# Value products in bursts of four chunks, and one mask load a period earlier, in a fused cross-attention block

## The edit

The value products are issued every fourth unit, four chunks at a time (units 0, 4 and 8), in place of every third unit, three chunks at a time. At the end, chunks 188 and 189 are issued together where it was 186 to 189. The load of the masks of batches 8 to 11 is issued at the end of period -1, right behind that of batches 4 to 7; that of batches 12 to 15 stays at the end of period 0.

```diff
-    NR, NT, NJ, NP_, NB4 = 3, 2, 2, 6, 4
+    NR, NT, NJ, NP_, NB4, BURST = 3, 2, 2, 6, 4, 4
...
-        MASK_LOADS = {(-1): (1,), 0: (2, 3)}
+        MASK_LOADS = {-1: (1, 2), 0: (3,)}
...
                     if n == LAST_GROUP + 1:
-                        for m in range(n - 1 - KC, n):
+                        for m in range((n - 1) // BURST * BURST, n):
                             pv(m)
                     elif LAST_GROUP < n - 1 < UNITS * NB:
                         pv(n - 1)
-                    elif 0 <= n - 1 < LAST_GROUP - 1 and (n - 1) % KC == KC - 1:
-                        for m in range(n - KC, n):
+                    elif 0 <= n - 1 < LAST_GROUP - 1 and n % BURST == 0:
+                        for m in range(n - BURST, n):
                             pv(m)
```

## The program it belongs to

```python
# q = layernorm(x), k = v = ctx_1024, mask is int32 (16, 1, 112, 375)
qh = split_heads(q @ Wq.T + bq)
kh = split_heads(k @ Wq.T + bq)
vh = split_heads(v @ Wq.T + bq)
scores = einsum('bhqd,bhkd->bhqk', qh, kh) / sqrt(16)
scores = where(mask == 0, -1e9, scores)
p_attn = softmax(scores, axis=-1)
a = einsum('bhqk,bhkd->bhqd', p_attn, vh)      # the value products
x = x + tanh(g_xattn[0]) * (merge_heads(a) @ Wo.T + bo)
x = x + tanh(g_ffn[0]) * int8_product(layernorm(x), rhs)
```

## Baseline

| what | before |
|---|---|
| time, median of 3 | 297.19 us |
| the profiled execution: time, span | 297.4 us, 295.6 us |
| PE busy | 273.5 us (93%) |
| DVE, ACT, POOL busy | 232.1, 189.8, 173.8 us |
| o_ps MATMUL (value products) x1512 | 49.8 us busy |
| PE share of the chain that ended last | 63% |
| DVE idle before the penalties of batches 8 to 11, for mask_sb | 4.16 us, until 56.01 us |
| PE waits for row_max of DVE, in total | 3.8 us, 4 times, longest 2.5 us |
| PE waits for m_t in q_stack, in total | 1.7 us, 4 times, longest 0.5 us |
| first m_t to q_stack in the chain: start, time | 30.48, 2.00 us |
| granted PE clock, slices 6 to 10 of 40 (36.9 to 73.9 us), in tenths | 9, 9, 8, 6, 9 |
| DMA rate, slices 5 to 8 (29.6 to 59.1 us) | 201, 183, 127, 232 GB/s |

### Profiler output for the unedited kernel

The page is one execution under the profiler, slowest core; times in us unless marked ns, Lnnn a source line. Parts: engine busy times, 40 slices in busy tenths (PEclk is TensorE's granted clock), DMA queues, the critical chain, the costliest instruction groups (busy, mean ns, idle before and its releaser), DMA issues.

```text
span 295.6 us, 9761 instructions
## 1 busy us (share of the span) xinstructions
PE 273.5 (93%) x3303; PEld 199.5 (67%) x3303; DVE 232.1 (79%) x799; ACT 189.8 (64%) x459; POOL 173.8 (59%) x425
## 2 busy tenths in 40 slices
PE   8597989699999999999999999999999999998882
PEld 7364655466777777777777777777777777666661
DVE  4649675457798989898989898989899888988363
ACT  9634558435767677676767676767676767576610
POOL 2566643333776767676767676767685867534241
PEclk9869999869999999999999999999999999999997
DMA  6767774953445454445545455464635543400001
GB/s 214 178 157 215 201 183 127 232 119 74 129 113 174 118 164 133 142 130 142 143 130 158 129 147 150 118 174 108 190 105 137 158 108 108 135 4 3 17 18 35
DMA packets 37538, 38.61 MB, mean 131 GB/s; under 512 B 17280, under 2 KB 35056, under 8 KB 37488
## 3 DMA queue, kind: packets, MB, share of 16 engines
q1 hardware_dynamic: 37488, 37.97, 48.0%
HBM read 11.57 MB, written 1.84 MB: 45 GB/s over the span
## 4 chain that ended last, share of the span: by engine, by line
PE 63%; issue 9%; DMA 8%; DVE 6%; POOL 6%; SPq 4%; ACT 2%; POOLq 0%; DVEq 0%; ACTq 0%
PE job_ps L365 21%; PE rows_ps L365 12%; PE o_ps L365 11%; PE st_ps L365 10%; PE job_ps L378 4%; DMA q_stack<-m_t 3%; DVE masked_scores L769 3%; DMA mask_sb<-mask_in 2%; SPq L290 2%; DMA bo_row<-bo_in 2%; PE job_ps L406 2%; PE job_ps L399 1%; POOL final L1098 1%; PE job_ps L433 1%; PE job_ps L385 1%
## 5 line engine op out<-in xcount | busy, mean ns | idle before, releaser
L769 DVE CUSTOM_DVE_ANT_0 masked_scores<-rows_ps,penalty 112x375 bf16<-112x375 f32 x256 | 131.3, 543 | 30.8 <-PE rows_ps L365 30.4
L595 ACT ACTIVATE p_t<-st_ps 128x448 f32<-128x448 f32 (+1 forms) x192 | 103.6, 542 | 40.0 <-PE st_ps L365 39.6
L365 PE MATMUL rows_ps<-k_stack,q_stack 96*112 96x375 bf16 x256 | 76.8, 340 | 4.2 <-DVE row_max L769 3.8
L365 PEld LDWEIGHTS st_ps<-q_stack,k_stack 99*128 99x128 bf16 x768 | 57.2, 99 | 23.3 <-issue 4.5
L365 PE MATMUL st_ps<-q_stack,k_stack 99*128 99x112 bf16 x768 | 69.7, 213 | 1.7 <-DMA q_stack<-m_t 0.8
L365 PE MATMUL o_ps<-p_t,v_ones 128*17 128x112 f32 x1512 | 49.8, 263 | 0.0
L365 PE MATMUL job_ps<-ctx_sb,wq_sb 128*128 128x375 f32 x128 | 48.7, 505 | 0.4 <-DVE scale_row L942 0.4
L365 PEld LDWEIGHTS rows_ps<-k_stack,q_stack 96*112 96x112 bf16 x256 | 29.3, 129 | 22.9 <-issue 9.3
L365 PEld LDWEIGHTS o_ps<-p_t,v_ones 128*17 128x17 f32 x1512 | 33.3, 97 | 11.3 <-issue 6.9
L1023 POOL TENSOR_TENSOR k_part<-k_rest,k_part 128x375 bf16<-128x375 f32 x32 | 28.6, 893 | 20.5 <-DVE k_part L778 16.6
L603 ACT ACTIVATE k<-job_ps,bq_sb 128x375 f32<-128x375 f32 x32 | 18.3, 573 | 28.2 <-PE job_ps L365 28.1
(11 more groups left out here) (110 smaller groups left out, 411.3 us busy)
## 6 DMA issues: line engine op xcount, KB each, us to landing
k_stack<-k_part SPq DMA_DIRECT2D x96, 192.0 KB, 2.9
ctx_sb<-ctx_t_in SPq DMA_DIRECT2D x16, 375.0 KB, 3.4
q_stack<-q_part SPq DMA_DIRECT2D x96, 56.0 KB, 2.4
mask_sb<-mask_in SPq DMA_DIRECT2D x4, 656.2 KB, 8.3
x_sb<-x_in SPq DMA_DIRECT2D x8, 224.0 KB, 3.6
out_dram<-final SPq DMA_DIRECT2D x7, 224.0 KB, 3.3
q_stack<-m_t SPq DMA_DIRECT2D x32, 5.2 KB
wq_sb<-wq_t_in SPq DMA_DIRECT2D x1, 256.0 KB, 2.8
```

The costliest lines, as they stand in the source:

```text
L365: return nc.tensor.matmul(out_, lhs_t, rhs, start=start, stop=stop, skip_group_check=True)
L595: nc.scalar.activation(p_t[0:CHUNK[c], n % NP_, :], st_ps[n % NT][0:CHUNK[c], 0:G * S], ACT.Exp).then_inc(s_p, 1)
L769: nc.vector.tensor_tensor_reduce(out=masked_scores[:, r % NR, :], in0=rows_ps[r % NR][0:S, 0:KEYS], in1=penalty[:, b, 0:KEYS], scale=1.0, ...
```

## Forecast, written ahead of the run

TensorE was taken to set the pace: 16 bursts fewer save 2 to 3.2 us, while the masks' 5.8 us is offset by 2.9 and about 2.9 us back. Predicted 294.2 us, between 288.5 and 296.8 us.

## On the chip

Run time went up by 2.4%.

The kernel is slower: 303.76 us (301.99 to 307.09, six runs) against 297.08 us beside it, a ratio of 1.0237 (95% interval 1.0191 to 1.0283). Measured again later on another occasion, the whole change took 301.34 us against 297.04 us, 1.0166 (1.006 to 1.0271). The loss is real in both; the medians differ by 6.7 and 4.3 us. The times are medians of all runs, and the ratios use only the runs within about 1.5% of a kernel's fastest.

The account below looks back on a forecast made before the run.

Parts of the forecast that it names:

- That TensorE sets the pace: From the second batch on TensorE has hardly an idle gap, a batch takes about 15.4 us; the bursts' saving is on its path.
- the slack of the probability tiles: Probability tiles still come free in time: a chunk needs the tile of six chunks earlier, whose burst ends a unit before.
- a second stall from late stack fills: Strongest way to a slower time: a second stall with its own slow stretch, near 299 us; slower by over 0.3%: 0.06.
- The gain of 0.13 to 0.2 us per batch: TensorE, one burst fewer per batch: one entry (0.10 us) and some start-up saved; 16 bursts fewer give 2 to 3.2 us.
- VectorE's stall of 4.16 us for them and the slow stretch behind it: Masks of batches 8 to 11, period 0: TensorE idles 2.55 us, then lower clock until about 63.97 us; 5.8 us in all.
- the new stall for the row maxima: Near 42 us, batch 0's maxima queue behind 672 KB: about 3.4 us, then lower clock; 2.9 and about 2.9 us back.
- the masks' part: Masks loaded a period earlier: 5.8 us saved, 2.9 and about 2.9 us back through a new stall, about nothing in all.

## Review

### Why the prediction was wrong

**The main cause.** The bursts of four make a batch 0.43 us longer, 15.8 in place of 15.37 us, because one of them, in unit 8, stands between the transpose of the row maxima and the output projection. These two are links of a loop that runs once per batch through TensorE, VectorE and GpSimd: variance, GpSimd's scale chain, VectorE's rounding and row maxima, GpSimd's split of the maxima, the transpose, the projection, the next variance. The burst lengthened the link from the transpose to VectorE's use of the projection from 1.99 to 2.74 us. With these value products moved ahead of the transpose, and nothing else changed, the kernel took 296.06 us, where the whole change took 303.76 and, again, 301.34 us, and a batch took 15.33 us. That the loss comes with the bursts and not with the masks is shown by the bursts alone, with the masks loaded as before: 300.51 and, again, 302.09 us, against 296.84 and 297.04 us for the kernel before.

**That TensorE sets the pace, so that all work saved on it is saved time: the step that failed.** It was true of the kernel before, but the loop through the other engines was only 0.3 us behind: freed of its slack it needed about 15.06 us, an estimate from its links, against TensorE's 15.37 us. The burst's 0.75 us made it 15.8 us, so the work saved on TensorE saved no time. The prediction looked for the slack of the probability tiles, for which no wait shows, and not at what the bursts' new places put between two jobs that other engines wait on. The way to a slower time that it did name, a second stall from late stack fills, shows in no trace: TensorE waited for row maxima, never for keys or queries on their way into the stacks. An engine without gaps shows that it is the limit; it does not show how near the next limit is.

**The gain of 0.13 to 0.2 us per batch: mis-sized, and too small.** TensorE's own work fell by about 0.39 us a batch. With GpSimd's subtraction k_rest cut from 375 to 8 columns, which shortens the loop, a batch takes 15.39 us of which 0.41 us is a wait, so 14.98 us of work, where the batch before had 15.37 us and no wait. In the kernel after the change all of it went into waiting, 0.42 us at the transpose and about 0.4 us in two smaller gaps, and the loop's 15.06 us would have left at most 0.31 us of it.

**VectorE's hold-up by GpSimd: not foreseen, and part of the loop before and after.** After, VectorE reaches q_low, its first step of the rounding, which needs the end of GpSimd's scale chain (to_int), just as GpSimd starts k_rest (159.61 and 159.53 us), and the instruction takes 0.97 us, ending 0.15 us after k_rest ends; where no GpSimd instruction is in the way, at the end of the run, it takes 0.35 us. Before, it came 0.5 us into k_rest, took 0.57 us and ended 0.15 us after k_rest as well. So the instruction got longer and the loop did not: k_rest follows to_int at once, and q_low ends 1.01 us after to_int in both kernels. The Trainium skill, page "SBUF — State Buffer", section "SBUF: two separate sides", says that VectorE and GpSimd share a port pair under an exclusive lock: of a GpSimd instruction and a VectorE instruction that runs in a two-port mode, or reads two inputs from SBUF, the one that starts first keeps the pair for the whole instruction and the other fully blocks. The trace of q_low agrees: it ends 0.15 us behind GpSimd's k_rest, however early it started; in which mode it ran no row shows. That the hold-up is a needed part of the loss was shown by cutting k_rest to 8 of 375 columns: q_low and q_round together fell by 0.43 us, the batch to 15.39 us, the kernel to 297.47 us. So the burst's place (0.75 us) is what the change added, and the hold-up (0.43 us of it could be taken away) was there already; without either one the batch is back at about 15.35 us.

A long hold-up is not by itself a loss. The centring instruction takes 1.51 us in ten of the eleven steady batches and 0.35 us in one, and the lap with 0.35 us took 15.78 us where its neighbours took 15.85 and 15.83, since VectorE has spare time at that place (after the short one it waited 0.83 us for row scores). In that one batch rstd, an instruction of GpSimd's scale chain, had started 0.06 us ahead of it:

```profile
155.27 0.55 POOL L1076 TENSOR_TENSOR rstd<-var,minus_half 112x1 f32<-112x1 f32 x1
155.33 0.35 DVE L877 TENSOR_SCALAR centred<-x,mv 112x256 f32<-112x256 f32 x1
```

In the next batch rstd was ahead by the same 0.06 us (171.10 and 171.16) and the centring was held up. The recorded starts alone do not tell which of the two it will be.

**The masks: VectorE's stall of 4.16 us for them and the slow stretch behind it did go, as forecast; the new stall for the row maxima was mis-sized.** The prediction took 672 KB at the rate of the queue for 2.9 to 3.3 us, every time, and the masks' part for nothing. With the mask load alone moved the kernel took 295.11 against 296.84 us, and TensorE waited 0.58 us for the row maxima; in other executions with the same loads ahead it waited up to 4.06 us. The transfer of these maxima took from 4.19 to 7.86 us to land in the five traces with the masks moved, 4.11 us in the kernel before. The granted clock behaved as read: after a wait of 3.52 us the row and score products went at the slower level from 47.7 us on (0.58 in place of 0.36 us for a score product), until about 51 us.

```profile
47.13 0.36 PE L365 MATMUL st_ps<-ident_bf,penalty 112*128 112x448 bf16 x1 [3.52 <-DMA q_stack<-m_t]
47.95 0.58 PE L365 MATMUL st_ps<-q_stack,k_stack 99*128 99x112 bf16 x4
```

The first stretch of the run came out 0.6 us longer in the profiled execution after than in the one before, so it explains little of the result. One more low stretch, a granted clock of 0.76 to 0.77 from 30 to 37 us, is not the masks' doing as far as the traces show: it stands in five of the eight traces, one of them with the masks loaded as before, and in each of the five TensorE had waited 0.92 to 2.01 us for row maxima at 25 to 27 us, before the moved load is issued; in the other three it had waited 0.63 us there.

**The end of the run: seen, not settled.** The lap behind the steady ones took 12.61 us before, 13.73 us with the bursts alone, and 15.1 us in both traces of the whole change. It was 13.53 us with the value products moved ahead of the transpose and 13.30 us with k_rest cut, both with the masks moved as well. The line of the stretches from 258 to 262 us after (TensorE, its weight loads, VectorE, ScalarE and GpSimd busy, then granted clock, DMA share, GB/s):

```profile
258.00:260.00 2.00, 1.60 (x10) 1.10 (x11) 2.00 (x10) 0.82 (x2) 1.36 (x5) 0.86 0.69 194
260.00:262.00 2.00, 2.00 (x26) 1.67 (x28) 1.46 (x7) 1.17 (x4) 1.77 (x5) 0.50 0.62 163
```

Once the key projections have run out, VectorE is the limit (2.00 of 2.00 us busy), TensorE waits for it several times by 0.2 to 0.5 us, and its clock then falls to the lower level, 0.50 here. With the bursts alone the same waits stand in the trace and the clock does not fall. Why it fell in one and not in the other was not tested.

### What to carry to other kernels

Before work is moved on the engine that sets the pace, follow each of its jobs that another engine waits for, from handover to handover, around to where the loop closes, and compare the loop's length without slack with the pace; here about 0.3 us a batch stood between them, and one burst of 0.75 us in the wrong place used it up. A late start counts as slack only if an earlier one would end earlier: q_low started 0.44 us after to_int before the change and 0.04 us after it since, and ended 1.01 us after it in both. Filler work belongs ahead of a wait, not between a wait and the job that others need next: moving the same burst from behind the transpose to ahead of it gave back 0.48 us a batch. The length of a wait does not tell the loss: with 0.43 us taken out of the loop the wait at the transpose stayed at 0.41 us, and only the time per batch moved.

### What the runs showed of the hardware

- GpSimd instructions that follow each other at once hold a VectorE instruction up through both: the centring took 1.51 us behind rstd and k_part (171.10 to 172.52 us), and 0.35 us where it was not held up. With k_rest cut to 0.20 us q_low still took 0.83 us, ending 0.14 us after the q_rest that came next.
- Four chunks in a burst cost 0.90 us where three cost 0.70. With one burst fewer TensorE's work per batch, its waits left out, fell by 0.39 us (15.37 to 14.98 us), more than the 0.10 us that one entry shows; where the rest comes from was not found.
- The time of a small transfer behind the same loads differs widely between executions: the row maxima of 5.2 KB behind two mask loads took 4.19, 5.59, 5.66, 7.32 and 7.86 us to land, and TensorE waited from 0.58 to 4.06 us for them.
